# A third one-hot buffer, four expert pairs split by VectorE, and unread matmuls between the places of the tokens

## What was changed

The places get a third buffer of one-hots (in the space of the gathered rows, as are the rows of group 3, which had shared a buffer with group 1). VectorE splits pair 5 in GpSimd's stead, and does eight of its sixteen pieces before the first unit. GpSimd starts its first pieces when the inputs of all groups are scaled. Two matmuls on constants, whose results nobody reads, follow each place but that of tile 6. The third shared gate/up is spread between the places, the second and third shared down products come behind them. HEAD goes from 14 to 12.

```diff
-    HEAD = 14
+    HEAD = 12
...
-        rows_g = [words(a, TG * H).rearrange("p (t n) -> p t n", t=TG) for a in (0, AT_ROWS)]
+        x_gathered = xg[:, :, :].rearrange("p r n -> p (r n)")
+        rows_g = [a.rearrange("p (t n) -> p t n", t=TG)
+                  for a in (words(0, TG * H), words(AT_ROWS, TG * H), words(0, TG * H), x_gathered[:, 0:TG * H])]
...
-        oh = [sel[:, 0:OHL + 2 * OHH], words(AT_OH, ROUTE)]
+        oh = [sel[:, 0:OHL + 2 * OHH], words(AT_OH, ROUTE), x_gathered[:, 0:OHL + 2 * OHH]]
+        OHB = len(oh)
...
-        BY_POOL, BY_DVE, POOL_FIRST = (0, 1, 5, 6, 7), (2, 3, 4), 2
+        BY_POOL, BY_DVE, POOL_FIRST = (0, 1, 6, 7), (2, 3, 4, 5), 2
+        AT_ONCE = 8
...   # GpSimd
+            pool.wait_ge(s_z, NG * KC)
             pieces(range(POOL_FIRST))
...   # ScalarE, to_rows
-                if stores[g % 2]:
-                    act.wait_ge(s_rowst[g % 2], 16 * stores[g % 2])
+                if g == 2 and 0 in CHUNKS:
+                    act.wait_ge(s_rowst[0], 16)
+                if g == 3:
+                    act.wait_ge(s_late, 16 * (NG - 1))
...   # ScalarE
             to_rows(2)
+            split_hi(2)
             to_rows(3)
-            split_hi(3)
             shared_silu(1)
             split_hi(3)
-            scale_one_hots(0)
-            scale_one_hots(1)
-            shared_silu(2)
-            split_hi(2)
-            scale_one_hots(2)
-            split_hi(1)
-            scale_one_hots(3)
-            split_hi(1)
-            scale_one_hots(4)
-            split_hi(1)
-            for t in range(5, TR):
+            for t in range(TR):
                 scale_one_hots(t)
-                if split[0] < 4 * 6:
+                if t == 8:
+                    shared_silu(2)
+                if t > 1 and split[0] < 4 * 6:
                     split_hi(1)
-            assert split[0] == 4 * 6
+            split_hi(4 * 7 - split[0])
...   # VectorE
-            one_hots(2)
-            shared_mul(2)
-            one_hots(3)
-            one_hots(4)
-            dve.wait_ge(s_teps, 1)
-            nc.vector.tensor_copy(te_all[:, :], ps_rank[:, 0:NT])
-            nc.vector.tensor_copy(te[:, 0:NT], ps_rank[0:1, 0:NT]).then_inc(s_te, 1)
-            for t in range(5, TR):
+            for t in range(2, TR):
                 one_hots(t)
+                if t == 5:
+                    dve.wait_ge(s_teps, 1)
+                    nc.vector.tensor_copy(te_all[:, :], ps_rank[:, 0:NT])
+                    nc.vector.tensor_copy(te[:, 0:NT], ps_rank[0:1, 0:NT]).then_inc(s_te, 1)
+                if t == 10:
+                    shared_mul(2)
+
+            def low_part(m):
+                n = 4 * BY_DVE[m // 4] + m % 4
+                raw, hi, lo = split_piece(n)
+                dve.wait_ge(s_whi, n + 1)
+                nc.vector.tensor_tensor(lo, raw, hi.bitcast(F32), ALU.subtract).then_inc(s_wlov, 1)
+
+            dve.wait_ge(s_idxps, 1)
+            chain(nc.vector.tensor_copy(idx_f, ps_idx[:, 0:NT]))
+            nc.vector.tensor_scalar(g_all[:, :], idx_f, -1.0 - TD * P, 0.0, ALU.add, ALU.max).then_inc(s_gidx, 1)
...
+            for m in range(AT_ONCE):
+                low_part(m)
             dve.wait_ge(s_sdown, SJ)
             nc.vector.memset(hid_e[:, :, I:HP], 0.0)
             nc.vector.memset(hid_e[:, :, HP + IR:HALF], 0.0).then_inc(s_pad, 1)
-            dve.wait_ge(s_idxps, 1)
-            chain(nc.vector.tensor_copy(idx_f, ps_idx[:, 0:NT]))
-            nc.vector.tensor_scalar(g_all[:, :], idx_f, -1.0 - TD * P, 0.0, ALU.add, ALU.max).then_inc(s_gidx, 1)
...
-                if 0 <= i < 4 * len(BY_DVE):
-                    n = 4 * BY_DVE[i // 4] + i % 4
-                    raw, hi, lo = split_piece(n)
-                    dve.wait_ge(s_whi, n + 1)
-                    nc.vector.tensor_tensor(lo, raw, hi.bitcast(F32), ALU.subtract).then_inc(s_wlov, 1)
+                if 0 <= i < 4 * len(BY_DVE) - AT_ONCE:
+                    low_part(AT_ONCE + i)
...   # TensorE
+            def busy(dst, count):
+                for _ in range(count):
+                    nc.tensor.matmul(dst, ones_sb[:, :], ones_sb[:, :].unsqueeze(1).to_broadcast([P, TG, P]),
+                                     start=True, stop=True)
...
             to_rows(2)
-            to_rows(3)
...   # the ranks
+            to_rows(3)
             shared_gu(1)
             shared_down(0)
-            shared_gu(2)
             zero_pass(True)
-            place(0)
-            place(1)
+            for t in range(TR):
+                place(t)
+                if t < 6:
+                    busy(bank(1), 2)
+                elif t > 6:
+                    if t == 7:
+                        pe.wait_ge(s_smul, 2)
+                    busy(bank(3), 2)
+                if t == 2:
+                    pe.wait_ge(s_tep, 1)
+                    nc.tensor.matmul(ps_rank[:, 0:NT], ones_sb[:, :], te_diag[:, 0:NT], start=True, stop=True).then_inc(s_teps, 1)
+                if t == 3:
+                    shared_gu(2, parts=(0,))
+                if t == 6:
+                    shared_gu(2, parts=(1,))
+            zero_pass(False).then_inc(s_idxps, 1)
             shared_down(1)
-            pe.wait_ge(s_tep, 1)
-            nc.tensor.matmul(ps_rank[:, 0:NT], ones_sb[:, :], te_diag[:, 0:NT], start=True, stop=True).then_inc(s_teps, 1)
-            place(2)
-            place(3)
-            place(4)
             shared_down(2)
-            for t in range(5, TR):
-                place(t)
-            zero_pass(False).then_inc(s_idxps, 1)
```

More of the change, by code:

```diff
@@ L326, in adaln_moe_ffn @@
         s_row = sem("hid_rows_ready")
-        s_rowst = [sem(f"hid_rows_stored{i}") for i in range(2)]
+        s_rowst = [sem(f"hid_rows_stored{g}") for g in range(NG)]
         s_late = sem("late_hid_stored")
@@ L413, in adaln_moe_ffn @@
         ROW_HALVES = [sum(len({(t - g * TG) // 2 for t in routed_tiles(g)}) for g in range(n + 1)) for n in range(NG)]
-        ROW_STORES = [len([g for g in CHUNKS if g % 2 == b]) for b in range(2)]
         PASS_END = [DENSE.index((p[-1], E - 1)) for p in PASSES]
@@ L456, in store_rows @@
                     sp.wait_ge(s_row, ROW_HALVES[g])
-                    sp.dma_start(routed_rows(hid_dram[:, 0:H], g), rows_g[g % 2][:, tiles[0] - g * TG:TG]).then_inc(s_rowst[g % 2], 16)
+                    sp.dma_start(routed_rows(hid_dram[:, 0:H], g), rows_g[g][:, tiles[0] - g * TG:TG]).then_inc(s_rowst[g], 16)
             load_weights(0)
@@ L543, in gather @@
                     oob_is_err=True).then_inc(s_xgin[s % RING], 16)
+            pool.wait_ge(s_z, NG * KC)
             pieces(range(POOL_FIRST))
-            for b in range(2):
-                pool.wait_ge(s_rowst[b], 16 * ROW_STORES[b])
+            for g in CHUNKS:
+                pool.wait_ge(s_rowst[g], 16)
             pool.wait_ge(s_wst, 16)
@@ L588, in split_hi @@
                             elif i == 6:
-                                act.wait_ge(s_rowst[1], 16 * ROW_STORES[1])
+                                act.wait_ge(s_rowst[1], 16)
                             two = slice(EL * i, EL * i + EL)
@@ L605, in hidden @@
                     nc.scalar.activation(hid[g][:, m], cond_banks(g)[m], ACT.Relu, bias=b2_sb[:, m:m + 1]).then_inc(s_hid, 1)
-            halves, stores = [0], [0, 0]
+            halves = [0]
             def to_rows(g):
@@ L612, in to_rows @@
                     return
-                buf = rows_g[g % 2]
-                if stores[g % 2]:
-                    act.wait_ge(s_rowst[g % 2], 16 * stores[g % 2])
+                buf = rows_g[g]
+                if g == 2 and 0 in CHUNKS:
+                    act.wait_ge(s_rowst[0], 16)
+                if g == 3:
+                    act.wait_ge(s_late, 16 * (NG - 1))
                 for b in range(2):
@@ L623, in to_rows @@
                                              bank(2 + b)[:, c:c + len(mine) * H], ACT.Copy).then_inc(s_row, 1)
-                stores[g % 2] += 1
             def exp(n):
@@ L636, in scale_one_hots @@
             def scale_one_hots(t):
-                reuse(act, s_idxmm, t - 1)
+                reuse(act, s_idxmm, t - OHB + 1)
                 act.wait_ge(s_hi1, t + 1)
-                nc.scalar.activation(hi_tok[t % 2], hi1[t % 2], ACT.Copy,
+                nc.scalar.activation(hi_tok[t % OHB], hi1[t % OHB], ACT.Copy,
                                      scale=token1_sb[:, TD + t:TD + t + 1]).then_inc(s_hit, 1)
@@ L712, in _ @@
                     nc.scalar.activation(y_sb[:, t % RING], ps_y, ACT.Copy).then_inc(s_yout, 1)
-                if 0 <= i < PIECES - 4 * 6:
+                if 0 <= i < 4:
                     split_hi(1)
@@ L834, in one_hots @@
             def one_hots(t):
-                b, of_tile = t % 2, slice(t * top_k, (t + 1) * top_k)
+                b, of_tile = t % OHB, slice(t * top_k, (t + 1) * top_k)
+                if t == 2:
+                    dve.wait_ge(s_rowst[3], 16)
```

(37 more changed lines are left out.)

## The program it belongs to

```python
def cond(v, q):                       # v (64, 32, 256), q (64, 128)
    q_emb = relu(q @ W3 + b3)
    x = (n * v + v.sum(1, keepdims=True)) * q_emb[:, None, :]
    return relu(x @ W2 + b2)

def ffn(x):                           # x (2048, 256)
    scores = softmax(x @ gate_w.T)
    topk_w, topk_ids = top_k(scores, 6)          # weights divided by their sum
    out = sum over the 16 experts e of c[:, e] * (silu(x @ Wg[e].T) * (x @ Wu[e].T)) @ w2[e].T
    return out + shared_swiglu(x)                # c is 0 where e was not chosen

x = x + ffn(cond(x, cond_1024))
```

## The kernel as it stood

| | |
|---|---|
| median of 3 runs | 402.5 us |
| profiled execution: its own time, its span | 403.77 us, 402.0 us |
| busy PE, DVE, ACT, POOL | 374.5, 295.3, 215.0, 211.3 us |
| granted TensorE clock, mean; 40 to 50, 60 to 70, 70 to 80 us | 0.962; 0.66, 0.72, 0.60 |
| last place ends, first dense matmul starts | 73.0, 72.8 us |
| first routed matmul starts | 103.93 us |
| the six matmuls of 352 columns of a dense unit, at clock 1.00 | one every 0.16 us |
| last matmul starts | 391.49 us |
| last gather of results starts | 396.28 us |

### One profiled run, no edit

The page is one execution under the profiler, slowest core; times in us unless marked ns, Lnnn a source line. Parts: engine busy times, 40 slices in busy tenths (PEclk is TensorE's granted clock), DMA queues, the critical chain, the costliest instruction groups (busy, mean ns, idle before and its releaser), DMA issues.

```text
span 402.0 us, 8372 instructions
## 1 busy us (share of the span) xinstructions
PE 374.5 (93%) x2612; PEld 349.0 (87%) x2612; DVE 295.3 (73%) x1001; ACT 215.0 (53%) x605; POOL 211.3 (53%) x208
## 2 busy tenths in 40 slices
PE   3997898999699999999999999999999999999990
PEld 2565466998599999999999999999999999999980
DVE  4999765798567777777777777667646886897776
ACT  1566497572366666666666666666533433343320
POOL 0093000499545555555555555544037777777774
PEclk9999697699899999999999999999999999999996
DMA  6999920100554444444445444446323433474434
GB/s 203 348 407 404 385 38 0 43 16 0 188 171 135 139 138 138 134 139 139 132 130 150 141 134 136 135 129 130 94 78 101 150 107 106 108 247 130 120 113 125
DMA packets 37082, 58.89 MB, mean 146 GB/s; under 512 B 8272, under 2 KB 26320, under 8 KB 37040
## 3 DMA queue, kind: packets, MB, share of 16 engines
q1 hardware_dynamic: 28832, 35.35, 25.5%
q0 software_dynamic: 8208, 23.00, 21.7%
HBM read 40.68 MB, written 17.64 MB: 145 GB/s over the span
## 4 chain that ended last, share of the span: by engine, by line
PE 71%; DVE 2%; DMA 1%; POOL 1%; issue 0%; ACT 0%; DVEq 0%; ACTq 0%
PE banks_a L1082 30%; PE banks_b L1160 14%; PE banks_b L948 10%; PE banks_a L1099 6%; PE banks_a L1160 5%; PE banks_b L1140 3%; PE banks_a L948 3%; DVE arena L884 1%; DMA y_sb<-y_by_slot,slot_of 1%; POOL w2r L535 0%; POOL w2m_lo L535 0%; DVE x_residual_dense L921 0%; DVE h L896 0%; ACT x_hi L706 0%; DVE h L898 0%
## 5 line engine op out<-in xcount | busy, mean ns | idle before, releaser
L540 POOL DMA_INDIRECT x_gathered<-hid_rows,g_all x93 | 89.0, 957 | 125.5 <-DVE x_lo L911 81.7
L691 ACT ACTIVATE silu<-banks_a 128x176 f32<-128x176 f32 (+1 forms) x159 | 51.7, 325 | 120.4 <-PE banks_a L1082 95.4
L896 DVE SCALAR_TENSOR_TENSOR h<-silu,w_slot,banks_a 128x176 f32<-128x176 f32 x93 | 36.9, 397 | 52.1 <-ACT silu L691 52.1
L1082 PE MATMUL banks_a<-w_hi,x_hi 128*128 x186 | 60.5, 325 | 3.5 <-DVE x_lo L911 3.5
L1082 PE MATMUL banks_a<-w_hi,x_lo 128*128 x186 | 60.4, 325 | 0.0
L1082 PE MATMUL banks_a<-w_lo,x_hi 128*128 x186 | 60.2, 324 | 0.0
L903 DVE TENSOR_TENSOR a_lo<-banks_b,a_hi 128x256 fp32r<-128x256 f32 x141 | 58.8, 417 | 0.3 <-ACT a_hi L699 0.3
L699 ACT ACTIVATE a_hi<-banks_b 128x256 fp32r<-128x256 f32 x141 | 54.1, 384 | 1.9 <-PE banks_b L948 1.7
L948 PE MATMUL banks_b<-ident_sb,h 128*128 128x128 f32 x282 | 54.4, 275 | 0.8 <-DVE h L898 0.7
L712 ACT ACTIVATE y_sb<-banks_b 128x256 f32<-128x256 f32 x93 | 35.7, 383 | 18.8 <-PE banks_b L1160 18.8
L948 PEld LDWEIGHTS banks_b<-ident_sb,h 128*128 128x128 f32 x282 | 38.6, 141 | 4.4 <-DVE h L898 1.8
(11 more groups left out here) (193 smaller groups left out, 1059.0 us busy)
## 6 DMA issues: line engine op xcount, KB each, us to landing
y_by_slot<-y_sb SPq DMA_DIRECT2D x93, 128.0 KB, 1.9
w_lo_raw<-w13T SPq DMA_DIRECT2D x8, 704.0 KB, 7.3
w2m_lo_raw<-w2mT SPq DMA_DIRECT2D x8, 256.0 KB, 7.6
w2r_raw<-w2rT SPq DMA_DIRECT2D x8, 256.0 KB, 8.7
hid_rows<-arena SPq DMA_DIRECT2D x3, 512.0 KB, 7.3
arena<-late_hid SPq DMA_DIRECT2D x3, 512.0 KB, 4.0
x_gathered<-hid_rows,g_all POOLq DMA_INDIRECT x93, 2.9
w_hi_raw<-xT SPq DMA_DIRECT2D x2, 512.0 KB, 7.1
```

Source lines behind the costliest of these rows:

```text
L540: nc.gpsimd.indirect_dma_start(out=xg[:, s % RING, :], out_offset=None, in_=hid_dram, in_offset=bass.IndirectOffsetOnAxis(ap=g_all[:, s:s ...
L691: nc.scalar.activation(sil[:, b, 0:cols], ps_gu[b][:, 0:cols], ACT.Silu).then_inc(s_sil, 1)
L896: nc.vector.scalar_tensor_tensor(hid_e[:, b, 0:I], sil[:, b, 0:I], w, ps_gu[b][:, I:I2], ALU.mult, ALU.mult)
L1082: last = nc.tensor.matmul(dst, a, w, start=(m == 0), stop=(m == 3 * KC - 1))
```

## On the chip

Change in run time: +0.56%.

The changed kernel takes 406.28 us (median of 12 runs) beside 403.86 us of the kernel before (12 runs): a ratio of 1.0056, 95% interval 1.0032 to 1.0079. It is slower by half a per cent.

The account below looks back on a forecast made before the run. The prediction took the front as a chain over VectorE, ScalarE and TensorE, and GpSimd's result gathers as last at the end. Gathers starting earlier gave 402.5 - 5.5 = 397 us, range 392.5 to 401.0.

Parts of the forecast that it names:

- The places (the matmuls that turn the one-hots into gather indices) start 1.7 us earlier: Front: GpSimd's weight halves wait until inputs are scaled, so the gather-index matmuls start 1.7 us earlier, near 51.2.
- the giving back: Front: GpSimd's work then runs beside the routing and returns some of the 2.3 us saved on VectorE's last scaling products.
- The places take 20.2 us, set by TensorE: Gather-index matmuls: a third buffer removes hand-overs between engines; TensorE sets about 20.2 us, ending near 71.5 instead of 73.0.
- The unread pairs are a plain cost of 5.3 us: TensorE among the gather-index matmuls: pairs of matmuls nobody reads, estimated at 0.45 us each, add 5.3 us.
- The first dense unit starts some 4 us later: Before the first dense unit: two shared down products and eight VectorE weight halves (about 6 us) delay it some 4 us.
- The first routed matmul near 99: Start of routed work: twelve dense units instead of fourteen and no 3.48 us wait bring the first routed matmul near 99.
- The gathers of the results are last, so the end moves with them by nearly 5 us: Kernel end: routed tiles come about 5 us earlier; GpSimd's result gathers follow and end last, moving the end nearly that.
- The strongest way to the other side in the forecast: First dense unit 8 us late instead of 4, TensorE at 1.2 GHz, end near 405; slower overall was given 0.08.
- The main line of the forecast: Whole kernel: an earlier front, a later first dense unit, then earlier routed tiles and gathers, ending at 397.0 us.

## Review

### Why the prediction was wrong

The forecast was 397.0 us, 5.5 us faster, and the kernel became 0.56% slower (406.28 us beside 403.86 us). The main cause is a block of work on VectorE: the eight weight halves (remainders of expert weights, one subtraction each) that it now does in one piece behind the gather indices, in front of its first product for a dense unit. The block lasts 7.4 us (76.33 to 83.75), and TensorE waits 4.93 us for it. With the same halves spread, one after each of VectorE's last eight one-hots, in a stretch where it had waited 8.3 us, the kernel took 400.48 us, 0.83% faster than before (ratio 0.9917): the block's place alone turns a gain into a loss. That gain is still smaller than the forecast's 1.4%, so other steps failed too.

The steps of the forecast:

- **The places (the matmuls that turn the one-hots into gather indices) start 1.7 us earlier because GpSimd waits for the inputs: failed, no gain by that wait is seen.** The scaling of the inputs did end 2.9 us earlier (22.54 instead of 25.47). But GpSimd's work then ran beside the routing, where an operation on 8 values took 1.21 us instead of 0.17, and the last mask was ready at 40.59 instead of 40.48. With that wait alone taken out the time was the same within its interval (ratio 1.0060 beside 1.0056). The forecast had seen the giving back and put it at 0.6 us of 2.3; it was all. The sum had a slip besides: 1.7 us before the old start of 54.21 is 52.5, not 51.2. The places began at 53.9. The third shared gate/up (3.6 us) no longer stood in front of them, but the second began 1.0 us later (44.72 instead of 43.72), as the transposes of the last rows now stand behind the matmuls on that mask, and then the first place waited 1.67 us for ScalarE, which does the silu of that gate/up and three roundings before it scales a one-hot.
- **The places take 20.2 us, set by TensorE: right in total, by luck, as its terms cancel.** They took 20.3 (53.88 to 74.2). The thirteen places alone took 9.9 instead of 11.3, and the third gate/up 3.5 instead of 3.6. The unread pairs took 6.2 instead of 5.3: ten took 0.45 us each, as forecast, and two 0.83 (twelve at 0.45 are 5.4, not 5.3). A wait for ScalarE made up most of the rest. So the places ended at 74.2 instead of 71.5, and the whole error there is that of their start: 1.3 us of it the slip in the sum, 1.4 the gain that did not come.
- **The unread pairs are a plain cost of 5.3 us: only half of the account.** Without them the places took 18.7 us, only 1.6 less. One half of the third gate/up then took 3.68 us instead of 1.88 at the lower clock, and TensorE waited 2.5 us among the places for VectorE and ScalarE, most of it for ScalarE.
- **The first dense unit starts some 4 us later: failed, it was 8.6 us** (VectorE's first product for it at 83.98 instead of 75.36). Of the 4.6 us that were missing 2.7 come from the end of the places. Most of the rest is the block: it was sized at about 6 us and took 7.4, its last half 2.04 us instead of 0.69 beside GpSimd.
- **The first routed matmul near 99: failed, 106.22.** The 3.48 us wait in front of it was removed as forecast, and two dense units fewer stood there, but the late start went through. With the halves spread it came at 101.20, 5.0 us earlier; 4.1 of these are the earlier first product, and 0.9 are left for the clock and all else behind it.
- **The gathers of the results are last, so the end moves with them by nearly 5 us: failed.** They moved 1.3 us later (397.60). The two dense units behind the routed ones lengthen the matmul stream, which had 4.8 us to spare and now ends at 396.78, as late as the gathers, and VectorE's last additions follow it without waiting for a gather. This would have held the gain back with the block out of the way, too: with the halves spread the last gather started 3.5 us earlier than before (392.75), but the last matmul 0.2 us later (391.71), and the profiled span was only 2.3 us shorter (399.7 instead of 402.0). With 14 dense units in front as before, and all else changed, the gathers are last again and the time is 408.03 us, so the shorter head does bring about 2.7 us; it hid a part of the loss.

The strongest way to the other side in the forecast, a first dense unit 8 us late with TensorE at 1.2 GHz behind the gap and a time near 405, is close to what happened. Of the two causes that it named the block is the one that a run confirms; for the unread matmuls a cost in the whole is not shown (404.37 us without them, intervals overlapping). The main line of the forecast set against the block a gain of the front that was not there.

On the clock, behind the 4.93 us wait the granted clock was 0.66 from 80 to 90 us, and 1.00 in the run with the halves spread, which has no such wait. The Trainium skill's page "TensorE: Matmul & The Clock Gate", section "Why this matters for your kernels", says to avoid long gaps between bursts of matmuls; these two traces agree. The low clock is not what sets the changed kernel apart from the one before, though: that one ran its first dense matmuls at 1.2 GHz too, from 72.8 to 77.8.

What is not settled: how the remaining parts (the third buffer, the earlier rows of group 3, pair 5 on VectorE) share what is left. They were not tried alone, and the third buffer cannot be told from the order of the places that came with it. Nor do two traces of the front settle a difference of a microsecond: in the five traces with the new order the places start between 52.2 and 54.7, with the second shared gate/up at 3.70 to 6.06 us.

### What to carry to other kernels

Work moved to an engine "because it has time" has to be put where that time is: VectorE waited 8.3 us, 4.2 between the one-hots and 4.1 behind the last, and the halves stood just after that, at the point where TensorE then waited 4.93 us for VectorE. Before taking a slowed operation as a gain, look at what will stand beside the other engine instead; here the slowing only moved. And where two streams end close together, as the matmuls and the gathers do here, count the slack between them (4.8 us) before moving work from one side to the other.

### What the hardware showed

How small an operation can be and still be held up was not expected. Beside GpSimd's subtractions a VectorE operation on 8 values per partition took 1.21 us instead of 0.17, one on 48 values 1.01 instead of 0.21 and one on 128 values 0.82 instead of 0.29, and each ended within 0.2 us of the end of a GpSimd operation. So the price was the rest of the GpSimd operation, whatever the size of the other. Not every operation pays it: a reciprocal on 8 values took 0.20 us in the midst of a GpSimd operation (at 33.34), as it did before without one. The Trainium skill's page "SBUF — State Buffer", section "SBUF: two separate sides", states that VectorE and GpSimd share a pair of ports, and that an operation that needs the pair holds it to its end; the three ends agree with that.

With two unread matmuls of 512 columns behind all places but one, the granted clock was 1.00 from 60 to 80 us; with these matmuls alone left out it was 0.84 and 0.66 in the two halves of that stretch. One half of a shared gate/up took 1.88 us with them and 3.68 without, a shared down product 1.96 and 3.75. But the pairs took 6.2 us of TensorE's own queue, and the places were 1.6 us longer with them than without.
